# First 512 tokens of the next stage inside the last two attention units, last division in the feed-forward stage

**Trace summary.** One profiled execution on the slowest core, in us unless ns is written; L12 is line 12 of the kernel. 1 busy time (PEld: TensorE's weight loads), 2 busy tenths in 40 slices (PEclk: granted clock), 3 DMA queues, 4 the chain that ended last, 5 costly groups with the idle time before them and its releaser, 6 DMA issues. The chain is left out here.

```text
span 2781.4 us, 66260 instructions
## 1 busy us (share of the span) xinstructions
PE 2666.0 (96%) x27665; PEld 1150.3 (41%) x27665; DVE 1847.3 (66%) x3152; ACT 1637.6 (59%) x2595; POOL 1751.5 (63%) x907
## 2 busy tenths in 40 slices
PE   5989969999999999999999999999599999999999
PEld 4444414434344443444444444434244444444444
DVE  6878568888888888888888888888432233233221
ACT  2334307888888888888888888888233123213312
POOL 1657616999989999999989999999422102210210
PEclk9999959999999999999999999999799999999999
DMA  6566321111101111111111111111201001101100
GB/s 225 182 184 195 113 74 32 38 27 42 38 27 43 37 35 37 35 29 42 30 35 43 29 43 34 34 33 42 74 1 46 32 15 46 46 1 46 46 16 16
DMA packets 121029, 148.79 MB, mean 53 GB/s; under 512 B 21233, under 2 KB 85873, under 8 KB 119709
## 3 DMA queue, kind: packets, MB, share of 16 engines
q1 hardware_dynamic: 119870, 143.74, 16.7%
q10 hardware_dynamic: 868, 0.86, 0.1%
HBM read 101.54 MB, written 42.75 MB: 52 GB/s over the span
## 5 line engine op out<-in xcount | busy, mean ns | idle before, releaser
L1145 DVE TENSOR_REDUCE block_max<-max_ps 128x1 f32<-128x512 f32 x2128 | 1343.4, 684 | 235.5 <-PE max_ps L1202 227.7
L1120 ACT ACTIVATE probs<-st_ps,sc 128x512 f32<-128x512 f32 x2048 | 1270.2, 687 | 291.7 <-PE st_ps L1242 287.6
L1042 POOL TENSOR_TENSOR psum<-probs 128x1024 f32<-128x1024 f32 x448 | 1055.0, 2378 | 178.3 <-PE l_ps L1270 178.3
L1202 PE MATMUL max_ps<-kst,qst 97*32 97x512 f16 x8512 | 854.0, 388 | 24.2 <-DMA kst<-mask_add 23.7
L1242 PE MATMUL st_ps<-qst,kst 99*32 99x512 f16 x8192 | 806.1, 379 | 0.1
L1257 PE MATMUL o_ps<-probs,vst 128*32 128x512 f32 x4112 | 532.4, 591 | 0.0
L1202 PEld LDWEIGHTS max_ps<-kst,qst 97*32 97x32 f16 x8512 | 235.8, 97 | 446.4 <-DVE block_max L1145 255.8
L1242 PEld LDWEIGHTS st_ps<-qst,kst 99*32 99x32 f16 x8192 | 225.2, 96 | 373.0 <-ACT probs L1120 211.2
L1571 POOL TENSOR_TENSOR hC<-hfC,hC 128x512 f16<-128x512 f32 x32 | 36.0, 1158 | 476.3 <-ACT hC L1525 476.3
L1439 PE MATMUL u_ps<-hC,w 128*128 128x512 f16 x1536 | 333.4, 379 | 1.6 <-ACT hC L1525 0.8
L1449 PE MATMUL y_ps<-w,gh 128*128 128x512 f16 x1536 | 334.0, 379 | 0.0
(11 more groups left out here) (115 smaller groups left out, 1623.3 us busy)
## 6 DMA issues: line engine op xcount, KB each, us to landing
raw<-in_L_cond_ff_w SPq DMA_DIRECT2D x16, 1024.0 KB, 8.6
kst<-k_hi SPq DMA_DIRECT2D x36, 256.0 KB
vst<-v SPq DMA_DIRECT2D x36, 256.0 KB, 2.9
qst<-q_hi SPq DMA_DIRECT2D x68, 128.0 KB, 2.9
inv_sum<-inverses SPq DMA_DIRECT2D x132, 64.0 KB, 2.0
xs<-in_x SPq DMA_DIRECT2D x8, 1024.0 KB, 10.4
v<-vt SPq DMA_DIRECT2D x8, 1024.0 KB, 5.9
xsC<-in_x SPq DMA_DIRECT2D x8, 1024.0 KB, 8.0
```

The source lines that it names most:

```text
L1042: pool.tensor_tensor(psum2[:, slot_of(u, j), heads, :], probs[:, k % NSLOT, heads, :], probs[:, (k + 1) % NSLOT, heads, :], ALU.add).then_ ...
L1120: act.activation(probs[:, kt % NSLOT, hd, :], st_ps[:, n % RING, :], ACT.Exp, scale=keep["sc"][:, C_ALPHA:C_ALPHA + 1]).then_inc(probs_rea ...
L1145: dve.reduce_max(block_max[:, par, j // NQ, j % NQ:j % NQ + 1], max_ps[:, slot, :], AX.X).then_inc(max_used, 1)
L1202: mm = pe.matmul(max_ps[c:c + HD, use % RING, :], qst[0:rows, u % NSLOT, hd, qt * P + c:qt * P + c + HD], kst[0:rows, u // NQ % 2, hd, kc ...
```

**Starting point.**

- time, median of 3 runs: 2785.68 us (2780.92 to 2786.26)
- the profiled execution: its time: 2783.17 us
- the profiled execution: its span: 2781.4 us
- TensorE busy: 2666.0 us, 96%
- VectorE busy: 1847.3 us, 66%
- ScalarE busy: 1637.6 us, 59%
- GpSimd busy: 1751.5 us, 63%

**Reference program.**

```python
q, k, v = (split_heads(ada_norm(x, cond, 1) @ w + b) for w, b in ...)
attn = softmax(q @ k.T / sqrt(HD))
out = attn @ v
x = x + out @ wo + bo
h = ada_norm(x, cond, 2)
return x + gelu(h @ ff_w1 + ff_b1) @ ff_w2 + ff_b2
```

**Change tried.**

- In the attention stage, block maxima, guard rows, queries and key and value tiles for units that don't exist are no longer computed or loaded.
- During the unit before the last one and the last one, chunk 0 of the feed-forward stage is loaded into the half of the key and value tiles that is no longer used; its projection and transposes go between the scores on TensorE (into `max_ps`), its residual, normalisation and affine step on VectorE behind the last maxima, the high halves on ScalarE and the low halves on GpSimd at the end of the attention stage.
- The division of the last unit (sums to memory, reciprocals, back to rows, multiply, split, store) moves into the feed-forward stage, beside chunk 0's up-projection.
- The feed-forward stage begins with chunk 0's up-projection, and its loop over chunks is written out.
- Tiles are shared between the two stages: half of the keys with `xs` and `ns`, half of the values with `os` and `hf`, half of the queries with `h`.

```diff
@@ attention_stage, SyncE @@
-                        load_queries((it * 2 + n // NQ) % NBG, n % NQ, n % NSLOT)
+                        if exists(unit + 2):
+                            load_queries(it * 2 + n // NQ, n % NQ, n % NSLOT)
                         sums_to_parts(unit - 1)
                         inverses_to_rows(unit - 1)
+                        if unit == NU - NQ + 1:
+                            load_first_tokens()
...
-                sums_to_parts(NU)
-                inverses_to_rows(NU)
-                store_out(NU, NU % 2, NBG - 1, NQ - 1)
@@ GpSimd @@
-                multiply(NU)
-                split_low(NU, NU % 2)
+                for f in range(FT):
+                    pool.wait_ge(first_hi, f + 1)
+                    pool.tensor_tensor(first.h[:, 1, f, :], first.hf[:, f, :], first.h[:, 0, f, :], ALU.subtract).then_inc(first_lo, 1)
@@ ScalarE @@
+                for f in range(FT):
+                    act.wait_ge(first_hf, f + 1)
+                    act.activation(first.h[:, 0, f, :], first.hf[:, f, :], ACT.Copy).then_inc(first_hi, 1)
                 copy_outputs(NU)
                 copy_sums(NU)
-                split_high(NU, NU % 2, NU // 2)
@@ VectorE @@
+                def first_front():
+
+                    dve.wait_ge(first_loaded, 48)
+                    for t in range(TT):
+                        dve.tensor_tensor(first.xs[:, t, :], first.xs[:, t, :], keep["row_bias"][:, 1, :], ALU.add)\
+                           .then_inc(first_bias, 1)
+                    for t in range(TT - 1):
+                        first_residual(t)
+
+                def first_normalise():
+
+                    first_residual(TT - 1)
+                    dve.wait_ge(first_x1, TT)
+                    layer_norm_stats(dve, Steps(dve, first_step), first.xs, stats, mv, var, tmp, rstd, first_passed)
...
-                        beside(it * BODY + u + 1, u)
-                reciprocals(NU)
+                        unit = it * BODY + u + 1
+                        if unit == NU:
+                            first_front()
+                        beside(unit, u)
+                first_normalise()
@@ TensorE @@
+        OP_AT = {(NU - 1, KT - 2 + n) if n < 2 else (NU, n - 2): divmod(n, len(SPLIT)) for n in range(TT * len(SPLIT))}
+        TURN_AT = {(NU, KT - 3): (0,), (NU, KT - 2): (1,), (NU, KT - 1): (2, 3)}
...
+                def first_tokens(unit, kt):
+
+                    if (unit, kt) in OP_AT:
+                        first_project(*OP_AT[unit, kt])
+                    for f in TURN_AT.get((unit, kt), ()):
+                        first_turn(f)
@@ feed_forward_stage, SyncE @@
-                load(0, 0)
+                division.sums_to_parts(sp, 16)
                 load(1, 1)
+                last_division()
                 over_chunks(sp, chunk)
@@ TensorE @@
-                project(0, 0)
-                transposes(0)
                 over_chunks(pe, chunk)
@@ VectorE @@
+        RECIPROCAL_AT, LAST_HIGH_AT = 2, 7
...
                 def chunk(c, par, last):
                     for m in range(MT):
+                        if c == 0 and m == RECIPROCAL_AT:
+                            last_reciprocals()
@@ ScalarE @@
+                def last_high():
+
+                    act.wait_ge(last_of_ready, 1)
+                    act.activation(ohl[:, 0, 0, :], of[:, :], ACT.Copy).then_inc(last_hi_ready, 1)
+
                 def chunk(c, par, last):
                     gelu(c, 0)
                     for m in range(MT):
+                        if c == 0 and m == LAST_HIGH_AT:
+                            last_high()
@@ GpSimd @@
-                add_bias(0, 0)
-                low(0, 0)
+                pool.wait_ge(last_inv_spread, 16 * GH)
+                pool.tensor_tensor(of[:, :], o_sb[:, :], inv_sum[:, :], ALU.mult).then_inc(last_of_ready, 1)
+                pool.wait_ge(last_hi_ready, 1)
+                pool.tensor_tensor(ohl[:, 0, 1, :], of[:, :], ohl[:, 0, 0, :], ALU.subtract).then_inc(last_lo_ready, 1)
                 add_last_bias(0, 0)
```

More of the change, by code:

```diff
@@ L168 @@
 TOP = 14
+LCOLS = GH * CH // P
 def column(t, n):
@@ L817, in _, with __init__, sums_to_parts, inverses_to_memory @@
                 over_chunks(pool, chunk)
-def attention_stage(nc, d, keep):
+class Division:
+    def __init__(self, d, tiles, stored, parted, inv_stored, spread):
+        self.d, self.t = d, tiles
+        self.stored, self.parted, self.inv_stored, self.spread = stored, parted, inv_stored, spread
+    def sums_to_parts(self, sp, count):
+        sp.dma_start(self.d["sums"], self.t["l_sb"][0:P:HD, :]).then_inc(self.stored, 16)
+        sp.wait_ge(self.stored, count)
+        sp.dma_start(self.t["l_part"][:, :], self.d["sums"].rearrange("h (j i) -> (h j) i", i=LCOLS)).then_inc(self.parted, 16)
+    def inverses_to_memory(self, sp, count):
+        sp.dma_start(self.d["inverses"].rearrange("h (j i) -> (h j) i", i=LCOLS), self.t["inv_part"][:, :])\
+          .then_inc(self.inv_stored, 16)
+        sp.wait_ge(self.inv_stored, count)
+    def inverses_to_rows(self, sp):
+        for hd in range(GH):
+            sp.dma_start(self.t["inv_sum"][hd * HD:(hd + 1) * HD, :], self.d["inverses"][hd].partition_broadcast(HD))\
+              .then_inc(self.spread, 16)
+class FirstTokens:
+    def __init__(self, shared):
+        tokens, outputs = shared["keys_or_tokens"], shared["values_or_outputs"]
+        self.xs, self.ns = tokens[:, 0], tokens[:, 1]
+        self.os = outputs[:, :, :].rearrange("p f t -> p (f t)").bitcast(F16).rearrange("p (a f t) -> p a f t", a=2, f=FT)
+        self.hf = outputs
+        self.h = shared["queries_or_h"]
+def attention_stage(nc, d, keep, shared):
     with ExitStack() as ctx:
@@ L872, in attention_stage @@
         guard_row = sb("guard_row", [NR, 2, 2, P], F16)
[L873 to L879, removed]
+        o_sb, l_sb, l_part, inv_part, inv_sum, of, ohl = (
+            shared[n] for n in ("o_sb", "l_sb", "l_part", "inv_part", "inv_sum", "of", "ohl"))
+        stats, mv, var, tmp, rstd = (shared[n] for n in ("statsC", "mvC", "varC", "tmpC", "rstdC"))
         st_ps = ps("st_ps", [P, RING, CH])
@@ L913, in attention_stage, with qst, exists, place_of_guard @@
         o_stored = [sem(f"o_stored{n}", "sync", 32) for n in range(2)]
+        first_loaded = sem("first_loaded")
+        first_bias = sem("first_bias")
+        first_op = sem("first_op")
+        first_x1 = sem("first_x1")
+        first_step = sem("first_step")
+        first_passed = sem("first_passed")
+        first_norm = sem("first_norm")
+        first_t = sem("first_t")
+        first_hf = sem("first_hf")
+        first_hi = sem("first_hi")
+        first_lo = sem("first_lo")
+        division = Division(d, shared, sums_stored, sums_parted, inv_stored, inv_spread)
+        def qst(slot):
+            return queries[slot // 2][:, slot % 2]
+        def exists(unit):
+            return unit <= NU
+        def place_of_guard(unit):
+            return GUARD_AT if exists(unit + 2) else NMAX - AHEAD
+        OP_AT = {(NU - 1, KT - 2 + n) if n < 2 else (NU, n - 2): divmod(n, len(SPLIT)) for n in range(TT * len(SPLIT))}
+        TURN_AT = {(NU, KT - 3): (0,), (NU, KT - 2): (1,), (NU, KT - 1): (2, 3)}
         def first_use(unit):
@@ L976, in sums_to_parts, with load_first_tokens @@
                     sp.wait_ge(out_copied, 2 * (before + 1))
-                    sp.dma_start(d["sums"], l_sb[0:P:HD, :]).then_inc(sums_stored, 16)
-                    sp.wait_ge(sums_stored, 16 * (before + 1))
-                    sp.dma_start(l_part[:, :], d["sums"].rearrange("h (j i) -> (h j) i", i=LCOLS)).then_inc(sums_parted, 16)
+                    division.sums_to_parts(sp, 16 * (before + 1))
                 def inverses_to_rows(before):
                     sp.wait_ge(inv_ready, before + 1)
-                    sp.dma_start(d["inverses"].rearrange("h (j i) -> (h j) i", i=LCOLS), inv_part[:, :]).then_inc(inv_stored, 16)
-                    sp.wait_ge(inv_stored, 16 * (before + 1))
+                    division.inverses_to_memory(sp, 16 * (before + 1))
                     sp.wait_ge(of_ready, START + before)
[L988 to L993, removed]
+                    division.inverses_to_rows(sp)
+                def load_first_tokens():
+                    for n in range(2):
+                        sp.wait_ge(o_stored[n], 32 + NU // 4 * 32)
+                    for p in range(2):
+                        sp.dma_start(first.os[:, p], d["o"][p][:, 0:CH].rearrange("(f p) t -> p f t", p=P))\
+                          .then_inc(first_loaded, 16)
+                    sp.dma_start(first.xs, d["x"][0:CH, :].rearrange("(t p) n -> p t n", p=P)).then_inc(first_loaded, 16)
+                for n in range(2):
+                    sp.dma_start(queries[n][ROW_MASK:ROW_MASK + 1].rearrange("o s h t -> o (s h t)"),
+                                 d["guard_keys"][1:2, n * 2:n * 2 + 2].rearrange("o h t -> o (h t)")).then_inc(mask_row_ready, 16)
```

(97 more changed lines are left out.)

111 lines of the change are left out of this document (57 added, 54 removed).

**After the run.** The edit saved 1.0% of the run time.

The kernel takes 2754.76 us (median of 4 runs, 2753.67 to 2757.22) where the one before takes 2785.23 us in the same series: ratio 0.9895, 95% interval 0.9878 to 0.9912. That is 30.5 us less, clear of the noise; 42 us were forecast, and the time lies above the forecast range.

A forecast was written before the change was run, and what follows sets the result against it. TensorE was taken to bound attention up to the last two units, GpSimd those two. Up-projection starting at 1979.5 instead of 2021.5 gains 42 us, division and written-out loop about cancelling: 2785.7 - 42 = 2743.7, forecast 2743 us (2737 to 2751).

The forecast's parts named there:

- The move of the seam: Between attention and feed-forward: the steady up-projection begins at 1979.5 us in place of 2021.5, a gain of 42 us.
- GpSimd's last sums 2.5 us earlier than before: End of the attention stage: the last two units gain 2.5 us, most in the last, so GpSimd's work ends sooner.
- These units then wait for GpSimd: Last two attention units: without the needless maxima, GpSimd's work sets their length, 44.3 us a unit in place of 48.1.
- The low clock: Start of the up-projection: TensorE, idle some 5 us, starts at the lower clock, charged 2 us.
- The last division in the feed-forward stage: First chunk's up-projection: ScalarE waiting for the division could delay gelus 1 or 2 us; writing out the loop returns about that.
- The way to be slower: First chunk and last unit: engines waiting for the division cost over 42 us, 2800 us; chance of over 0.2% slower 0.02.

**Why the prediction was right in direction and 12 us too low.**

The main cause of what was gained: the last unit's division and the loads, projection, statistics, transposes and split of chunk 0 (the first 512 tokens of the feed-forward stage) no longer stand between attention and feed-forward. In effect the up-projection begins at 1992.4 us in place of 2021.5, which is 29.1 us of the 29.5 by which the profiled spans differ.

The main cause of what is missing: on VectorE, instructions that read two tensors from SBUF, or go as a tensor_scalar from SBUF to SBUF, were held while GpSimd added without a pause. In the last unit the step of chunk 0's normalisation that adds EPS to the variance took 8.79 us in place of 0.17. TensorE, which works in order, stood 7.66 us before chunk 0's transposes, and then worked 4 us at a granted clock of 0.57. With one operand or the result of these steps in PSUM, the memory into which TensorE writes, and the work otherwise the same but for four small instructions more, the step took 0.17 us in the middle of GpSimd's additions, and the kernel 2745.81 us in place of 2754.76: 8.95 us, inside the forecast range.

The Trainium skill, SBUF — State Buffer, section SBUF: two separate sides, says that VectorE's instructions with two SBUF inputs or in a two-port mode and GpSimd's instructions lock a shared pair of ports for a whole instruction, and the other one blocks. The traces agree with the kind of instruction, and in places with the length: with the projection spread out, three small steps ended each with one instruction of GpSimd. GpSimd was held as well where VectorE's 128x512 additions got in: its pair of additions took 5.28 us in place of 4.70 in the change. The traces differ in how long a hold can be: in the change the step that adds EPS was passed over by several additions of 2.4 us each in a row and went on only when GpSimd stopped.

Step by step:

- **The move of the seam.** The forecast let the up-projection begin behind GpSimd's last work in the attention stage: 4.5 us for the low halves of chunk 0, 0.8 us between the stages and 2 us of low clock. Measured: low halves 4.48 us, 1.14 us between the stages (1989.59 to 1990.73), 1.7 us of low clock. This step was right, its two small misses cancelling out; what it started from was too early.
- **GpSimd's last sums 2.5 us earlier than before.** This step failed. They ended at 1984.03, where 1971.1 was assumed, 12.9 us later. Of these, 9.2 are the hold and its stall: from GpSimd's fourth pair of key tiles in the unit before to the end of its additions in the last unit it is 86.9 us in the change, 77.7 with the operands in PSUM. Another 1.5 are no effect of the last units: that far apart were the two traces already one unit earlier (1897.15 and 1895.61).
- **"These units then wait for GpSimd", at 44.3 us a unit, and 2.5 us gained.** This step failed too. It held for no part of the last unit up to its tenth key tile: without the hold the distance above was 77.7 us against 78.0 before, 0.3 us gained, and the 2.2 us missing are the rest of the 12.9. The 2.5 us were not worked out from rows, and the forecast counted TensorE's freed time over the whole unit; in fact the projection fills the first ten key tiles. There, in two key tiles, eight matmuls of 0.216 us replace eight blocks of maxima, and two changes of tiling, there and back, come on top (0.45 us): two tiles took 6.50 us against 6.07 before. With a third of the projection and no bias additions, on top of the PSUM operands, two tiles took 14.02/3 = 4.67 us, the additions ended 4.1 us sooner, and the kernel took 2742.34 us. That is also why finer mixing did not help: single projection matmuls between the scores made it 7.86 us for two tiles, and 2758.7 us in all.
- **The low clock.** It was charged once, at the seam. It came twice, the second time behind the stall inside the last unit.
- **The last division in the feed-forward stage.** The forecast allowed for 1 or 2 us of gelus that wait behind it, and for about as much back from writing out the loop. None came: the reciprocals started at 2002.33, GpSimd multiplied at 2007.37, ScalarE's copy ran at 2014.48 between gelus that went on every 2.59 us. From its effective start the feed-forward stage took 759.5 us against 759.9, so writing out the loop brought at most a few tenths too.
- **The way to be slower.** Named was that "the in-order engines lock step badly", with ScalarE or VectorE waiting for the last division and TensorE for them, and it was put aside because "nothing in the rows points there". TensorE did wait for VectorE, but VectorE did not wait for the division: GpSimd's additions held it. That nothing pointed there holds for the rows that were read. The trace of the kernel before does show it, in the projection stage, where the same small steps of the normalisation run beside GpSimd and end with its instructions, at 1.0 to 1.1 us in place of 0.17:

```profile
162.00 2.27 POOL L784 TENSOR_TENSOR h<-hf,h 128x512 f16<-128x512 f32 x2
163.28 1.01 DVE L115 TENSOR_SCALAR var<-mv 128x4 f32<-128x4 f32 x1
164.23 2.26 POOL L797 TENSOR_TENSOR qhl<-turned,qhl 128x512 f16<-128x512 f32 x2
164.33 1.08 DVE L117 TENSOR_SCALAR tmp<-var 128x4 int32<-128x4 int32 x1
165.44 1.08 DVE L118 TENSOR_SCALAR rstd<-tmp 128x4 int32<-128x4 int32 x1
```

What stays open: why one held step slips in behind a single GpSimd instruction and another waits for several. With a third of the projection both came in one run: the first bias addition took 24.91 us, each of the other three about 2.85. Whether it depends on how soon GpSimd's next instruction is ready wasn't tried.

**What to carry to other kernels.**

When work moves beside other work, look at each instruction's neighbours, not only at the engines' free time: on VectorE, steps with two SBUF inputs or tensor_scalars from SBUF to SBUF beside a GpSimd that never pauses took up to 8.79 us instead of 0.17 here, and an operand or result in PSUM freed them. Look for the same instructions beside the same neighbour elsewhere in the trace that is already there. A long hold may cost nothing until something else gets faster, so see who waits for it each time. And count freed time where the new work lands, key tile by key tile: the engine that is full there sets the pace, whatever the average over the unit says.

**What was not expected of the hardware.**

- A VectorE instruction on 128x4 numbers took 8.79 us beside GpSimd's additions. The four bias additions of 128x512 took 21.71 us in the change, and 33.20 us when GpSimd paused less. In the same stretches four BATCH_NORM_STATS2 (2.47 us), the residual with one input in PSUM (0.75) and a reciprocal with one SBUF input took their usual times:

```profile
1944.08 0.25 DVE L1213 RECIPROCAL inv_part<-l_part 128x16 f32<-128x16 f32 x1
```

- The variance step did not hold GpSimd: its additions took 9.37 us for four in the change and 9.38 before. VectorE's larger instructions did. Of the four bias additions of the change one took 15.55 us, the middle ones about 2.85, and the last, in a pause of GpSimd, 0.68; while they got in, two additions of GpSimd took 5.28 us in place of 4.70.

```profile
L1263 DVE TENSOR_TENSOR keys_or_tokens<-keys_or_tokens,row_bias x4: 680/2853/15553, 1912.5 to 1933.5; 128x512 f32<-128x512 f32 x4
```

- A change between 32-column and 128-column matmuls on TensorE costs 0.11 us each way. With the projection spread out, eight changes there and back in two key tiles made 1.8 us of 7.86.
